# One graph-attention layer and one quantised layer on one core: front part with joined adjacency rows, f32 turns of x, score columns by TensorE, and an order of steps of its own for each engine

## The chip, the cores and the metric

The kernel runs on 1 core of one Trainium2 chip. The metric is the device time of a run in microseconds (us). Before the change the median of 3 runs is 669.71 us (668.64 to 670.41). TensorE (PE; its weight loads are listed as PEld), VectorE (DVE), ScalarE (ACT), GpSimd (POOL) and SyncE (SP, which here only issues transfers) run their own instruction streams and meet at semaphores.

## The reference

```python
h = jnp.maximum(_layernorm(x, axis=-1), 0.0)
x = x + _L0_gnn_ref(h, adj, L0_gnn_W_seq, L0_gnn_a1, L0_gnn_a2, L0_gnn_W_out, L0_gnn_b_out)
h = jnp.maximum(_layernorm(x, axis=-1), 0.0)
x = x + _L1_gnn_ref(h, adj, L1_gnn_adj_scaling_factor, L1_gnn_weight, L1_gnn_wgt_alpha, L1_gnn_act_alpha, L1_gnn_act_alpha2)
...
seq = (x @ W_seq).reshape(N, H, DH)
score1 = jnp.einsum('nhd,d->hn', seq, a1)
score2 = jnp.einsum('nhd,d->hn', seq, a2)
scores = score1[:, :, None] + score2[:, None, :]
scores = jax.nn.leaky_relu(scores, negative_slope=ALPHA)
scores = scores + (1.0 - adj)[None, :, :] * MASK_VAL
attn = jax.nn.softmax(scores, axis=-1)
hidden = jnp.einsum('hij,jhd->ihd', attn, seq).reshape(N, D_IN)
hidden = hidden @ W_out + b_out
return jax.nn.elu(hidden)
...
support_q = _act_quant(support, act_alpha2, bit)
support_delta = act_alpha2 / (2 ** bit - 1)
output = jnp.matmul(adj / adj_scaling_factor, support_q / support_delta)
```

N is 2048 nodes, D_IN 512, H 16 heads of DH 32. The last lines belong to the second layer, which the change leaves alone; it reads the turned adjacency again.

## The kernel before

The 2048 rows are 16 tiles of 128 (NT). The kernel has three stages, one after the other, and the change concerns the first.

**Front part** (stage A, from `for t in range(A_STEPS)` on each engine: POOL L376, ACT L437, DVE L620, PE L876). For each row tile t it loads 256 KB of x and 1 MB of adjacency (SP, L263 and L265), takes the layer norm (DVE L614, L618; POOL L326 to L335), writes relu(norm) twice, as f16 (ACT L444) and as f32 (L445), and POOL subtracts the two to get a low f16 half (L389). PE turns (transposes) both halves, 8 instructions of 128x128 (L890); DVE copies them out (L650). The adjacency tile is cast to f16 with its row sums (ACT L453), gets 1 added to empty rows (DVE L642, L644), and PE turns it in 16 instructions (L899); ACT (L462) and DVE (L653) write the two halves into `adjT`, one byte per entry. From the turned halves PE makes the tile of `seq` (12 matmuls of 512 columns, L911, kept by DVE at L634) and 32 score columns (12 matmuls, L871, kept by DVE at L638). The score columns of the weight are W_seq times a1 and a2, made by DVE (L584, L591) and POOL (L343). Every engine does the same steps of each tile in an order fixed by the loop, each wait in place.

Scores of four tiles at a time are turned (L881, f32), copied out (ACT L458) and stored to DRAM (SP L278). When all are stored, each head's row is loaded back, broadcast to 128 partitions (`row_load`, L281). DVE and ACT prepare exponentials (L665 to L686, L464 to L470).

**Stage B** goes head by head: ACT makes 11 or 12 of 16 mask tiles (L497), DVE the others (L720) and the AND with `adjT` (L728), PE multiplies masks and values (L939, L943), DVE collects (L737 to L757) and stages the next head's values (L764 to L769). A head's mask slot is shared by every second head. The front part's buffers lie in the same `region` as the masks, and the masks of heads 0 and 1 other than the first group wait for `region_left` (PE, L921).

**Stage C** (W_out, the second layer, output) begins at about 530 us and is not touched.

## Time and profile before

| | us |
|---|---|
| median of 3 runs | 669.71 |
| profiled execution | 669.74 |
| its span, first to last instruction | 668.0 |
| busy: PE / DVE / ACT / POOL | 573.3 / 552.9 / 498.0 / 104.5 |
| ACT's first mask of head 0 (L497) | 118.43 |

The span is what the profiler sees; 1.74 us of the profiled execution lie outside it. Busy time is a sum of durations; neighbouring instructions of one engine overlap a little, so the distance between two starts is a better price than a duration. The granted clock of TensorE is written as a share of full speed: 1.00 is 2.4 GHz, 0.50 is 1.2 GHz.

### The profile page before, as it was taken

To read this page: it belongs to the slowest core of one execution; us is meant where nothing else is said; L and a number is where in the kernel's file an instruction comes from. 1 tells how busy PE (TensorE), PEld (TensorE's weight loads), DVE (VectorE), ACT (ScalarE), POOL (GpSimd) and SP (SyncE) were. 2 spreads that over 40 slices of the span, in tenths; PEclk is the share of its full clock that TensorE was granted. 3 is DMA by queue.
4 is the path that set the end of the run, shared out by engine and by line. 5 is a ranking of instruction groups with operands and counts; after the bars stand their busy time and mean duration, and the time that the engine had idled before them with its cause. 6 is when DMAs were issued, how large, how long until landed. Compare 5 with 4: busy or idle time off the path is not lost.

```text
span 668.0 us, 21657 instructions
## 1 busy us (share of the span) xinstructions
PE 573.3 (86%) x9669; PEld 480.3 (72%) x9669; DVE 552.9 (83%) x698; ACT 498.0 (75%) x376; POOL 104.5 (16%) x179
## 2 busy tenths in 40 slices
PE   0379995395999989989999999899889889999998
PEld 0245563395999989989899999899889734444443
DVE  3699996579999998999998999989997469996322
ACT  3469992999999999999989998997910267886000
POOL 2455650200000000000100400000000145542000
PEclk9989999598999989999989999999999999999999
DMA  7367871110011011211011011011006100000222
GB/s 232 147 220 242 291 277 50 82 66 31 36 66 45 24 67 46 86 66 64 5 66 67 3 65 66 4 66 66 3 2 217 40 0 2 1 2 1 94 79 79
DMA packets 14529, 51.18 MB, mean 77 GB/s; under 512 B 2273, under 2 KB 2529, under 8 KB 10337
## 3 DMA queue, kind: packets, MB, share of 16 engines
q1 hardware_dynamic: 14432, 49.72, 21.0%
q8 instruction: 82, 1.34, 0.8%
q14 instruction: 15, 0.11, 0.1%
HBM read 45.39 MB, written 4.33 MB: 74 GB/s over the span
## 4 chain that ended last, share of the span: by engine, by line
DVE 44%; PE 28%; ACT 10%; issue 10%; DMA 4%; POOL 2%; SPq 1%; DVEq 0%; POOLq 0%; ACTq 0%
DVE region L728 13%; PE bank L939 10%; DVE region L720 8%; PE bank L956 8%; ACT region L497 8%; PE bank L943 5%; DVE sums L737 5%; DMA region<-in_x 3%; PE bank L911 3%; DVE sums L750 2%; DVE region L814 2%; DVE vtmp L764 2%; DVE vparts L846 1%; DVE lnst L816 1%; DVE region L826 1%
## 5 line engine op out<-in xcount | busy, mean ns | idle before, releaser
L939 PE MATMUL bank<-vparts,region 128*128 128x132 f16 x4096 | 374.1, 223 | 42.1 <-DVE sums L737 26.0
L939 PEld LDWEIGHTS bank<-vparts,region 128*128 128x128 fp8e4 x4096 | 369.5, 98 | 45.8 <-issue 45.6
L943 PE MATMUL bank<-vparts,adjT 128*128 128x66 f16 x4096 | 373.4, 194 | 1.3 <-issue 1.3
L943 PEld LDWEIGHTS bank<-vparts,adjT 128*128 128x128 fp8e4 x4096 | 367.4, 99 | 0.4 <-issue 0.4
L497 ACT ACTIVATE region<-s1row,sharps 128x2048 fp8e4<-128x2048 f32 x184 | 349.4, 1989 | 16.1 <-DMA s1row<-s_rows 12.4
L728 DVE TENSOR_TENSOR region<-region,adjT 128x2048 uint32<-128x2048 uint32 x64 | 146.4, 2288 | 12.6 <-ACT region L497 11.5
L720 DVE TENSOR_SCALAR region<-s1row,negs 128x2048 uint8<-128x2048 f32 x72 | 91.4, 1279 | 0.6 <-DMA s1row<-s_rows 0.6
L737 DVE TENSOR_REDUCE sums<-bank 128x132 f32<-128x264 f32 x128 | 49.4, 425 | 19.2 <-PE bank L943 19.2
L956 PE MATMUL bank<-region,adjT 128*128 128x512 f16 x256 | 56.1, 379 | 0.0
L956 PEld LDWEIGHTS bank<-region,adjT 128*128 128x128 fp8e4 x256 | 25.0, 98 | 30.2
L911 PE MATMUL bank<-region,vtmp 128*128 128x512 f16 x192 | 44.8, 383 | 0.0
L1007 PE MATMUL bank<-wout,region 128*128 128x512 f16 x192 | 44.1, 379 | 0.0
L419 POOL TENSOR_TENSOR vparts<-seqh,vparts 128x512 f16<-128x512 f32 x16 | 18.3, 1144 | 153.8 <-ACT vparts L512 153.8
L512 ACT ACTIVATE vparts<-seqh 128x512 f16<-128x512 f32 x16 | 9.9, 622 | 42.5 <-DVE seqh L757 42.5
L851 DVE SCALAR_TENSOR_TENSOR s1row<-bank,fscale,region 128x512 f32<-128x512 f32 x16 | 11.7, 750 | 35.1 <-PE bank L956 35.1
L890 PE MATMUL bank<-identh,region 128*128 128x128 f16 x128 | 10.7, 231 | 32.2 <-POOL region L389 32.1
L890 PEld LDWEIGHTS bank<-identh,region 128*128 128x128 f16 x128 | 8.2, 103 | 36.5 <-issue 28.2
L453 ACT ACTIVATE region<-region 128x2048 f16<-128x2048 f32 x16 | 30.3, 1897 | 5.0 <-DMA region<-in_adj 5.0
L1007 PEld LDWEIGHTS bank<-wout,region 128*128 128x128 f16 x192 | 18.6, 98 | 21.5
L911 PEld LDWEIGHTS bank<-region,vtmp 128*128 128x128 f16 x192 | 17.9, 99 | 19.5 <-issue 1.1
L538 ACT ACTIVATE region<-bank 128x1024 f16<-128x1024 f16 x16 | 16.4, 1023 | 13.2 <-PE bank L984 13.2
L389 POOL TENSOR_TENSOR region<-region 128x512 f16<-128x512 f32 x16 | 21.9, 1369 | 10.9 <-issue 10.5
(129 smaller groups left out, 555.0 us busy)
## 6 DMA issues: line engine op xcount, KB each, us to landing
region<-in_adj SPq DMA_DIRECT2D x16, 1024.0 KB, 5.9
s1row<-s_rows SPq DMA_DIRECT2D x16, 1024.0 KB, 4.6
region<-in_x SPq DMA_DIRECT2D x16, 256.0 KB, 3.3
region<-in_x SPq DMA_DIRECT2D x4, 1024.0 KB, 9.7
out_x<-s1row SPq DMA_DIRECT2D x16, 256.0 KB, 2.0
region<-in_L_gnn_W_seq SPq DMA_DIRECT2D x1, 1024.0 KB, 8.3
vparts<-in_L_gnn_W_out SPq DMA_DIRECT2D x1, 1024.0 KB, 8.3
vparts<-in_L_gnn_weight SPq DMA_DIRECT2D x1, 1024.0 KB, 5.2
```

Source lines behind the costliest of these rows:

```text
L389: pool.tensor_tensor(h16[:, t % 2, 1], hf[:, t % 2], h16[:, t % 2, 0], ALU.subtract).then_inc(hlow_ready, 1)
L453: act.activation(adjb[:, b, :], adjf[:, b, :], ACT.Copy, accum_out=deg[:, t:t + 1]).then_inc(adj_cast, 1)
L497: act.activation(masks[:, h % SLOTS, key, :], s1row[:, h % SLOTS, :], ACT.Sigmoid, bias=sharps[:, key, h:h + 1], scale=SHARP, saturate=Fal ...
L720: dve.tensor_scalar(masks8[:, h % SLOTS, key, :], s1row[:, h % SLOTS, :], negs[:, key, h:h + 1], float(ONE8), ALU.is_ge, ALU.mult).then_in ...
L728: dve.tensor_tensor(masksw[:, h % SLOTS, tiles], masksw[:, h % SLOTS, tiles], adjTw[:, tiles], ALU.bitwise_and).then_inc(masks_ready, 1)
L737: dve.tensor_reduce(sums[:, h % 2, QB * b:QB * (b + 1)].rearrange("p q a c -> p (q a) c"), bank[b][:, 0:QB * HC].rearrange("p (k l c) -> p ...
L890: ins = pe.transpose(bank16[u % 2][:, part * KC + c, :], h16[:, u % 2, part, c * P:(c + 1) * P], identh[:])
L911: ins = pe.matmul(bank[2 + u % 2][:], hT[:, u % HB, a, c, :], wseq16[:, c, b, 0:D], start=c == 0 and n == 0, stop=c == KC - 1 and n == 2)
L939: pe.matmul(bank[b][:, q * HC:(q + 1) * HC], masks[:, j % SLOTS, key, tile], vparts[:, j % 2, key, :], start=key == 0 and q == 0, stop=Fal ...
L943: ins = pe.matmul(bank[b][:, q * HC + 2 * C:(q + 1) * HC], adjT8[:, key, tile], vparts[:, j % 2, key, 2 * C:HC], start=False, stop=key == ...
L956: ins = pe.matmul(bank[t % 8][:], adjT8[:, jt, t * P:(t + 1) * P], supq[:, jt, :], start=jt == 0, stop=jt == NT - 1)
L1007: ins = pe.matmul(bank[2 + u % 2][:], hidT[:, u % 2, a, c, :], wout16[:, c, b, :], start=c == 0 and n == 0, stop=c == KC - 1 and n == 2)
```

## The change

- **Adjacency.** A transfer brings 2 MB: 256 rows, two neighbouring rows (2p, 2p+1) in partition p. DVE packs them into one f16 number, first row + 256 x second row (`pack`, 8 times), ACT sums the first row (`degrees`, 8), DVE derives both empty-row flags and adds them (`fix_empty`). PE turns the packed tile: 8 x 16 instructions instead of 16 x 16. ACT alone writes the result, as 16-bit numbers (`keep_adjacency`, 16 instructions); its two bytes are the two neighbouring columns of `adjT`.
- **x.** Loaded in four transfers of 1 MB into `s1row`. One f32 relu per tile (ACT), PE turns the f32 tile (4 instructions, `transpose_h`), ACT writes the high f16 half out of PSUM (`high_halves`), DVE the low half (`low_halves`). POOL no longer subtracts, and its layer-norm scalars have 8 buffers instead of 2.
- **Weight.** PE turns W_seq in f32 (16 instructions) and multiplies it by block columns of a1 and a2 (16 instructions, `score_columns`); the maximum over partitions goes over PE. The vectors a1, a2 come in by 8 small transfers from ACT's queue.
- **seq** is kept by ACT (`keep_seq`) and no longer by DVE. Scores are kept by DVE four tiles at a time.
- **Order.** Tables give each step of each tile a step number from 0 to 25; each engine goes through the steps in its own order. The last scores come in step 21, the last `seq` tiles in step 24. ACT makes the first mask of head 0 at the start of step 25.
- **Behind the front part.** `region_left` is gone. The four 0.5 KB parameter loads stand behind the adjacency loads in SP's queue; W_out and b_out are loaded behind the first two head rows; then the empty-row flags go to DRAM and back, 2048 numbers of 4 bytes each way, ahead of the row of head 2. `stage_values` is called for 12 and 4 tiles for head 0, and its first product is two instructions for every head.

```diff
+        adjf = carve(4 * N).rearrange("p (b r n) -> p b r n", b=2, r=2)
+        packed = wout16[:].rearrange("p c l n -> p (c l n)").rearrange("p (b n) -> p b n", b=2)
+        xs = s1row[:].rearrange("p b (t n) -> p b t n", t=4)
...
+        TURN_STEPS = [0, 0, 2, 3, 3, 4, 5, 7, 8, 8, 10, 13, 15, 15, 16, 19]
...
+        SEQ_STEPS = [1, 2, 3, 6, 7, 9, 9, 14, 15, 17, 20, 21, 23, 23, 24, 24]
...
+        KEEP_STEPS = [2, 7, 10, 11, 13, 22, 24, 25]
...
+            sp.dma_start(wseq, w_seq.rearrange("(c p) n -> p c n", p=P)).then_inc(wseq_in, 16)
+            def x_load(c):
+                if c >= 2:
+                    sp.wait_ge(h_ready, 4 * c - 4)
+                sp.dma_start(xs[:, c % 2], x.rearrange("(c t p) n -> c p t n", p=P, t=4)[c]).then_inc(x_in[c % 2], 16)
+            def adj_load(t):
                 if t >= 2:
-                    sp.wait_ge(h_ready, t - 1)
-                    sp.dma_start(xs[:, t % 2, :], x[t * P:(t + 1) * P, :]).then_inc(x_in[t % 2], 16)
-                    sp.wait_ge(adj_cast, t - 1)
-                sp.dma_start(adjf[:, t % 2, :], adj[t * P:(t + 1) * P, :]).then_inc(adj_in[t % 2], 16)
-                if t == 1:
-                    for a, v in enumerate((a1, a2)):
-                        sp.dma_start(arow[:, a, :], v.rearrange("(a n) -> a n", a=1).broadcast_to((P, DH))).then_inc(arow_in, 16)
-                    for n, v in (("adj_sf", adj_sf), ("wgt_alpha", wgt_alpha), ("act_alpha", act_alpha),
-                                 ("act_alpha2", act_alpha2)):
-                        sp.dma_start(pc(n), v.broadcast_to((P, 1))).then_inc(par_in, 16)
+                    sp.wait_ge(adj_packed, t - 1)
+                    sp.wait_ge(adj_deg, t - 1)
+                sp.dma_start(adjf[:, t % 2], adj.rearrange("(t p r) n -> t p r n", p=P, r=2)[t]).then_inc(adj_in[t % 2], 16)
...
+            x_load(0)
+            x_load(1)
+            for t in range(NP):
+                adj_load(t)
+                if t == X_BEHIND[0]:
+                    x_load(2)
+                if t == X_BEHIND[1]:
+                    x_load(3)
+            for n, v in (("adj_sf", adj_sf), ("wgt_alpha", wgt_alpha), ("act_alpha", act_alpha), ("act_alpha2", act_alpha2)):
+                sp.dma_start(pc(n), v.broadcast_to((P, 1))).then_inc(par_in, 16)
...
-            sp.dma_start(wstage3, w_out.rearrange("(c p) n -> p c n", p=P)).then_inc(wout_in, 16)
...
             for c in range(NT // 4):
                 store_s1(c)
             sp.wait_ge(s1_stored, 16 * NT)
             for h in range(SLOTS):
                 row_load(h)
+            sp.wait_ge(wa_ready, 1)
+            sp.dma_start(wstage3, w_out.rearrange("(c p) n -> p c n", p=P)).then_inc(wout_in, 16)
+            sp.dma_start(brow[:], b_out.rearrange("(a n) -> a n", a=1).broadcast_to((P, D))).then_inc(brow_in, 16)
+            sp.wait_ge(empty_done, 2 * NP)
+            sp.dma_start(empty_dram.rearrange("(t p r) -> p t r", p=P, r=2), pairs[:], allow_slow_non_contiguous=True
+                         ).then_inc(empty_stored, 16)
+            sp.wait_ge(empty_stored, 16)
+            sp.dma_start(empty[:], empty_dram.rearrange("(t p) -> p t", p=P), allow_slow_non_contiguous=True
+                         ).then_inc(empty_in, 16)
...
+            def degrees(t):
+                act.wait_ge(adj_in[t % 2], 16 * (t // 2 + 1))
+                if t >= 1:
+                    act.wait_ge(adj_deg, t)
+                act.activation(wqflat, adjf[:, t % 2, 0, :], ACT.Copy, accum_out=deg[:, t:t + 1]).then_inc(adj_deg, 1)
...
+            def high_halves(t):
+                act.wait_ge(hTp_ready, t + 1)
+                if t >= HB:
+                    act.wait_ge(seqp_ready, t - HB + 1)
+                    act.wait_ge(scorep_ready, t - HB + 1)
+                act.activation(hT(t)[:, 0].rearrange("p c n -> p (c n)"), bank[t % 2][:], ACT.Copy).then_inc(hT_high, 1)
...
+            def keep_adjacency(t):
+                for half, (full, done) in enumerate(((adjp_lo, adjT_lo), (adjp_hi, adjT_hi))):
+                    act.wait_ge(full, t + 1)
+                    act.activation(adjT16[:, 8 * half:8 * half + 8, t * P:(t + 1) * P], bank16[5 + half], ACT.Copy, scale=MONE
+                                   ).then_inc(done, 1)
...
+            for a, v in enumerate((a1, a2)):
+                for i in range(4):
+                    act.dma_start(blocks[i * DH:(i + 1) * DH, a, i:i + 1], v.rearrange("(d o) -> d o", o=1)).then_inc(arow_in, 16)
+            weights_high()
+            relu(0)
+            relu(1)
+            keep_wseqT()
+            first = list(act_tiles(0, 0))
+            for s in range(A_STEPS):
+                if s == A_STEPS - 1:
+                    act.wait_ge(s1row_in[0], 16)
+                    act.wait_ge(negs_ready, 2)
+                    mask(0, first[0])
...
+            for key in first[1:]:
+                mask(0, key)
...
+            def low_halves(t):
+                dve.wait_ge(hT_high, t + 1)
+                dve.tensor_tensor(hT(t)[:, 1].rearrange("p c n -> p (c n)"), bank[t % 2][:],
+                                  hT(t)[:, 0].rearrange("p c n -> p (c n)"), ALU.subtract).then_inc(hT_ready, 1)
...
+            def pack(t):
...
+                    dve.wait_ge(adjp_hi, t - 1)
+                dve.scalar_tensor_tensor(packed[:, t % 2], adjf[:, t % 2, 1], PAIR, adjf[:, t % 2, 0], ALU.mult, ALU.add,
+                                         accum_out=dsum[:, t:t + 1]).then_inc(adj_packed, 1)
...
+                                  ).then_inc(empty_done, 1)
...
+                link(dve.scalar_tensor_tensor(fixes[:, t:t + 1], pairs[:, t, 1:2], PAIR, pairs[:, t, 0:1], ALU.mult, ALU.add))
+                dve.tensor_scalar(packed[:, t % 2], packed[:, t % 2], fixes[:, t:t + 1], None, ALU.add).then_inc(adj_fixed, 1)
...
+            statistics(0)
...
+            for s in range(A_STEPS):
+                for c in at_step(S1T_STEPS, s):
+                    keep_scores(c)
...
+                for t in at_step(LOW_STEPS, s):
+                    low_halves(t)
+                for t in at_step(PACK_STEPS, s):
+                    pack(t)
+                if s == WA_STEP + 1:
+                    split_score_columns()
+                for t in at_step(PACK_STEPS, s):
+                    fix_empty(t)
+                for t in at_step(STAT_STEPS, s):
+                    statistics(t)
...
-                dve.tensor_tensor(vtmp[:, h % 2], seqh[:, :, h, :].unsqueeze(1).to_broadcast([P, 2, NT, C]),
-                                  expab[:, :, :, h].unsqueeze(3).to_broadcast([P, 2, NT, C]), ALU.mult).then_inc(scaled, 1)
...
+                for a in range(2):
+                    ins = dve.tensor_tensor(part[:, a], seqh[:, tiles, h, :],
+                                            expab[:, a, tiles, h].unsqueeze(2).to_broadcast([P, count, C]), ALU.mult)
+                ins.then_inc(scaled, 1)
...
                     own_masks(h, g)
+                    if h == 0 and g == 0:
+                        dve.wait_ge(seqp_ready, NT)
+                        dve.wait_ge(seq_done, NT)
+                        stage_values(0, slice(MOST, NT))
...
+            def transpose_h(t):
...
+                for c in range(KC):
+                    ins = pe.transpose(bank[t % 2][:, c * P:(c + 1) * P], hf[:, t % 2, c * P:(c + 1) * P], identf[:])
+                ins.then_inc(hTp_ready, 1)
...
+            def transpose_adjacency(t):
...
+                    for j in range(8):
+                        key = 8 * half + j
+                        ins = pe.transpose(bank16[5 + half][:, j, :], packed[:, t % 2, key * P:(key + 1) * P], identh[:])
+                    ins.then_inc(full, 1)
...
+            for j in range(KC):
+                for c in range(KC):
+                    ins = pe.transpose(bank[3 + j][:, c * P:(c + 1) * P], wseq[:, c, j * P:(j + 1) * P], identf[:])
+            ins.then_inc(wT_full, 1)
...
+                for c in range(KC):
+                    for j in range(KC):
+                        ins = pe.matmul(columns[:, c, :, 4 * j:4 * j + 4], wseqT[:, j, c * P:(c + 1) * P], blocks[:],
+                                        start=True, stop=True)
+                ins.then_inc(wa_full, 1)
...
+            pe.matmul(bank[7][:, 0:P], pc("ws_part").to_broadcast([P, P]), identf[:], start=True, stop=True
+                      ).then_inc(ws_max_ready, 1)
+            for s in range(A_STEPS):
+                for u in at_step(SCORE_STEPS, s):
+                    scores(u)
+                for t in at_step(TURN_STEPS, s):
+                    transpose_h(t)
+                for c in at_step(S1T_STEPS, s):
+                    transpose_scores(c)
+                if s == WA_STEP:
...
+                for t in at_step(ADJ_STEPS, s):
+                    transpose_adjacency(t)
```

PE's end of the front part, before. One tile's turns of x (L890), of adjacency (L899), scores (L871) and `seq` (L911) follow each other; L881 is the turn of four tiles' scores, and L921 releases `region_left`.

```order
L890 MATMUL bank<-identh,region 128x128 x8
L899 MATMUL bank<-identh,region 128x128 x16
L871 MATMUL bank<-region,vtmp 128x32 x12
L911 MATMUL bank<-region,vtmp 128x512 x12
L881 MATMUL bank<-identf,s 128x128
L890 MATMUL bank<-identh,region 128x128 x8
L899 MATMUL bank<-identh,region 128x128 x16
L911 MATMUL bank<-region,vtmp 128x512 x12
L871 MATMUL bank<-region,vtmp 128x32 x36
L911 MATMUL bank<-region,vtmp 128x512 x12
L881 MATMUL bank<-identf,s 128x128
L921 MATMUL bank<-identf 128x128
```

And now its last rows (L1019 turns x, L995 scores, L1037 turns scores, L1009 `seq`, L1031 adjacency):

```order
L1019 MATMUL bank<-identf,region 128x128 x4
L1009 MATMUL bank<-region,vtmp 128x512 x12
L995 MATMUL bank<-region,sums 128x32 x24
L1037 MATMUL bank<-identf,s 128x128
L1009 MATMUL bank<-region,vtmp 128x512 x12
L1031 MATMUL bank<-identh,wout 128x128 x16
L1009 MATMUL bank<-region,sums 128x512 x24
L1031 MATMUL bank<-identh,wout 128x128 x16
L1009 MATMUL bank<-region,sums 128x512 x24
```

The turn of the last scores stood behind everything; it has moved ahead of five `seq` tiles and two adjacency turns.

ACT at the end of its front part now (L514 copies turned scores, L508 writes adjacency, L502 keeps `seq`, L519 to L525 the exponentials, L529 masks):

```order
L514 ACTIVATE s1T<-bank 128x128
L508 ACTIVATE adjT<-bank 128x8x128 x2
L502 ACTIVATE seqh<-bank,par 128x16x32
L519 ACTIVATE expab<-expab 128x512
L521 ACTIVATE uvals<-uvals 128x512
L525 ACT_TABLE_LOAD
L525 ACTIVATE par<-par 128x1
L508 ACTIVATE adjT<-bank 128x8x128 x2
L502 ACTIVATE seqh<-bank,par 128x16x32 x2
L529 ACTIVATE region<-s1row,sharps 128x2048
L508 ACTIVATE adjT<-bank 128x8x128 x2
L502 ACTIVATE seqh<-bank,par 128x16x32 x2
```

Before, the exponentials stood last, right ahead of the masks; now four adjacency writes and four `seq` writes come behind them, and the first mask stands ahead of the last two of each.

SP's queue behind the adjacency loads, now:

```order
L298 DMA region<-in_adj 128x4096 x4
L309 DMA par<-in_L_gnn_adj_scaling_factor 128x1
L309 DMA par<-in_L_gnn_wgt_alpha 128x1
L309 DMA par<-in_L_gnn_act_alpha 128x1 x2
L316 DMA s_rows<-s1T 16x128 x16
L319 DMA s1row<-s_rows 128x2048 x2
L328 DMA vparts<-in_L_gnn_W_out 128x4x512
L329 DMA brow<-in_L_gnn_b_out 128x512
L331 DMA empty_rows<-pairs 128x8x2
L334 DMA empty<-empty_rows 128x16x1
L319 DMA s1row<-s_rows 128x2048 x6
```

The parameter loads stood behind the second adjacency load before, W_out and b_out ahead of the stores of scores; the two transfers of flags (L331, L334) are new.

## Rows read from the trace of the kernel before

**Rows 1.** Windows view, two stretches: length, busy us per engine (instructions), clock, DMA share, GB/s.

```profile
core 0: us, PE busy (x) PEld busy (x) DVE busy (x) ACT busy (x) POOL busy (x), PEclk, DMA share, GB/s
60.00:100.00 40.00, 38.84 (x445) 25.47 (x444) 37.47 (x73) 38.46 (x47) 22.93 (x34) 1.00 0.80 287
162.00:530.00 368.00, 344.81 (x7601) 342.41 (x7598) 344.31 (x360) 312.38 (x169) 11.09 (x9) 0.98 0.15 54
```

**Rows 2.** Chain of waits, 97 to 102 us: start us, us, engine, tile, line.

```profile
97.38 0.89 PE bank L899 x16
98.27 0.29 PE bank L871 x12
98.56 2.60 PE bank L911 x12
101.16 0.11 PE bank L881
101.27 0.45 PE bank L890 x8
```

**Rows 3.** Timeline of ACT, one row tile: start us, us, instruction.

```profile
63.91 0.80 ACT L444 ACTIVATE region<-region,lnnm,lnrs 128x512 f16<-128x512 f32 x1
64.62 0.80 ACT L445 ACTIVATE region<-region,lnnm,lnrs 128x512 f32<-128x512 f32 x1
65.32 1.90 ACT L453 ACTIVATE region<-region 128x2048 f16<-128x2048 f32 x1
...
67.22 1.00 ACT L462 ACTIVATE adjT<-bank 128x1024 uint8<-128x1024 f16 x1
```

**Rows 4.** Timeline of SP's queue: two loads of x, six tiles apart.

```profile
61.23 0.33 SPq L263 DMA_DIRECT2D region<-in_x  x1
...
87.71 0.33 SPq L263 DMA_DIRECT2D region<-in_x  x1
```

**Rows 5.** Timeline of ACT at the end of the front part.

```profile
110.72 0.28 ACT L458 ACTIVATE s1T<-bank 128x128 f32<-128x128 f32 x1 [7.49 <-PE bank L881]
112.73 0.63 ACT L464 ACTIVATE expab<-expab 128x512 f32<-128x512 f32 x1 [1.74 <-DVE expab L675]
...
115.19 0.20 ACT L470 ACTIVATE par<-par 128x1 f32<-128x1 f32 x1
118.43 13.35 ACT L497 ACTIVATE region<-s1row,sharps 128x2048 fp8e4<-128x2048 f32 x7 [3.04 <-DMA s1row<-s_rows]
```

**Rows 6.** Timeline of DVE, last mask step of head 1.

```profile
162.18 2.29 DVE L728 TENSOR_TENSOR region<-region,adjT 128x2048 uint32<-128x2048 uint32 x1 [0.83 <-ACT region L497]
```

**Rows 7.** Timeline of SP's queue at the start: first load of x, load of W_seq.

```profile
0.72 0.39 SPq L257 DMA_DIRECT2D region<-in_x  x1
...
1.64 0.43 SPq L259 DMA_DIRECT2D region<-in_L_gnn_W_seq  x1
```

**Rows 8.** DMA issues: size of each, median us from issue to landing.

```profile
region<-in_L_gnn_W_seq SPq DMA_DIRECT2D x1, 1024.0 KB, 8.3
...
par<-in_L_gnn_act_alpha SPq DMA_DIRECT2D x2, 0.5 KB, 12.4
```

**Rows 9.** Line 301, four loads of 1 MB of x in stage C.

```profile
DMA to landing us min/median/max: 5.8/9.7/11.5
```

**Rows 10.** Timeline of TensorE's weight loads around one f32 turn.

```profile
100.79 0.14 PEld L881 LDWEIGHTS bank<-identf,s 128*128 128x128 f32 x1
101.00 0.54 PEld L890 LDWEIGHTS bank<-identh,region 128*128 128x128 f16 x8
```

**Rows 11.** Group of line 547: busy us, mean ns.

```profile
L547 ACT ACTIVATE vparts<-bank,par 128x512 f32<-128x512 f32 x16 | 10.9, 679 | 2.3 <-PE bank L996 2.2
```

**Rows 12.** Groups of DVE's instructions by line and form: busy us, mean ns.

```profile
L764 DVE TENSOR_TENSOR vtmp<-seqh,expab 128x1056 f32<-128x1056 f32 x16 | 20.0, 1252 | 0.1
L653 DVE TENSOR_SCALAR adjT<-bank 128x1024 uint8<-128x1024 f16 x16 | 19.4, 1215 | 1.0 <-PE bank L899 1.0
...
L634 DVE TENSOR_SCALAR seqh<-bank,par 128x512 f32<-128x512 f32 x16 | 11.6, 727 | 4.7 <-PE bank L911 4.4
...
L753 DVE TENSOR_TENSOR comb<-sums 128x528 f32<-128x528 f32 x15 | 10.6, 708 | 0.5
```

**Rows 13.** Windows view, the stretch with the lowest clock of the front part.

```profile
38.00:42.00 4.00, 3.42 (x27) 2.64 (x28) 3.94 (x9) 3.77 (x5) 1.00 (x3) 0.63 0.45 135
```

514 lines of the change are left out of this document (255 added, 259 removed).

## The prediction

> **What bounds the kernel now.** I read the windows view first. Between 60 and 100 us PE, DVE and ACT are all busy over 93% at once (38.84, 37.47 and 38.46 of 40 us), so no engine alone is the limit there; in the head loop from 162 us on it is PE and DVE [rows 1]. Next the chain of waits for the front part. One tile costs PE 0.89 (adjacency) + 0.29 (scores) + 2.60 (`seq`) + 0.45 (x) = 4.23 us [rows 2]. ACT's timeline gives one tile as 0.71 + 0.70 (two relus) + 1.90 (cast and sum) + 0.90 (adjacency out; 1.00 less the 0.10 by which neighbours overlap) = 4.21 [rows 3]. The real period, from SP's queue, is (87.71 - 61.23) / 6 = 4.41 us [rows 4]: two engines of 4.2 in lockstep lose 4 to 5%. Last the end of the stage. ACT copies the last scores at 110.72 and begins the first mask at 118.43; seven masks take 13.35, so 1.91 each, and the second begins at 120.3 [rows 5]. At 162.18 the last step of head 1 still waits for ACT's mask [rows 6]. 23 masks from 118.43 on are 43.9 us and end at 162.3. So **ACT's masks carry the chain from the front part into the head loop**, and every us by which they begin earlier is a us of the total, unless the head loop loses it again (rivals 3 and 5).
>
> So the question is when ACT is free for masks, and whether the row of head 0 is there.
>
> **The start.** W_seq was the third load, issued at 1.64 [rows 7], and landed 8.3 us later [rows 8], at 9.9. It is now the first, at 0.7, and a first load of 1 MB took 5.8 in stage C [rows 9], which gives 6.5. I take 8, about the middle, since eight small transfers of ACT's queue run beside it. Then DVE's maximum over it (as long as another 128x2048 instruction, 2.29 [rows 6]), the exchange over PE and five small steps of 0.20 [rows 5]: ACT begins at 11.5. Weight halves, two relus and the four copies of the turned weight, then one high and one low half, let PE begin its first `seq` near 19. The small transfers are hidden: nobody reads the blocks before step 3.
>
> **PE from 19 us on.** 16 x 2.60 = 41.6 for `seq`; 16 x 0.29 = 4.6 for scores; 8 x 0.89 = 7.1 for adjacency, half of before [rows 2]. New are f32 instructions: 14 tiles x 4 turns, 16 block products, 4 turns of scores, 76 in all. On the chain an f32 turn costs 0.11 [rows 2]. Its weight load alone shows 0.14, and from its start to the next load 0.21 [rows 10]. I take 0.11, the only row in which the load is hidden as it will be in a row of turns: 8.4 us; 0.21 would be 7.6 more and is the upper bound. Sum 61.7, so PE could end at 80.7, and the last `seq` tile is kept at 81.4.
>
> **ACT from 11.5 on.** 16 relus x 0.70 = 11.3; 8 sums x 1.90 = 15.2; 32 adjacency writes were 16 plus DVE's 16, now 16 x 0.90 = 14.4 [rows 3]. High halves and `seq` are 32 instructions of 128x512 out of PSUM, 0.68 each by the nearest such row [rows 11], less 0.10: 18.6; four weight copies 2.3; two weight halves 1.8; four copies of scores 0.7; the exponentials 2.7, unchanged (112.73 to 115.4) [rows 5]. Sum 67.0, so 78.5; the one early mask of 1.91 stands before the second, so the second mask could begin at 80.4. PE and ACT, summed apart, come to the same place, 81.
>
> **DVE, POOL and the transfers.** DVE loses 19.4 of adjacency writes and 11.6 of keeping `seq` [rows 12]; eight packs, at 2.29 like the other instruction that reads two full 128x2048 tiles [rows 6], add 18.3, and the low half replaces a copy. It ends some 10 us below PE: not the bound, though each pack sits ahead of a low half that PE waits for. POOL keeps its scalars alone. The loads are 22 MB; 287 GB/s at a share of 0.80 [rows 1] is 359 at full share, or 61 us: hidden, but only if each pair of rows is given back in time.
>
> **Waits.** No sum sees them. Before, 4 to 5% of 4.2 us per tile were lost; on 67 us that is 3. Now three engines and the loads lie within some 10 us of each other, the adjacency buffers (two, of 2 MB) need both DVE and ACT to come free, and PE's adjacency turn in step 21 waits for an ACT write in step 22. I take 7 us, with 0 and 14 as the bounds. The second mask then begins at 88 instead of 120.3: **32.3 us saved**.
>
> **The row of head 0.** From the last copy of scores to the first mask passed 7.7 us (110.72 to 118.43) [rows 5]. The last scores now come 5 x 2.60 + 2 x 0.89 = 14.8 us ahead of PE's end. With PE's end near 87 they are turned near 72, and the row is there near 80. ACT wants it ahead of its first mask and its last four writes (2 x 0.90 + 2 x 0.58), at 88 - 1.9 - 3.0 = 83. So 3 us are spare; if they went, the row would be what is late next.
>
> **What the head loop pays.** The first product of `stage_values` becomes two instructions of 528 elements: 2 x 0.708, less 0.10 overlap, against 1.252 [rows 12], 0.06 to 0.16 more, say 0.08, for the 14 heads in which DVE is on the chain: 1.2 us. W_out's later load and the moved scales are hidden: their readers come at head 1 and head 2, over 20 us later.
>
> **Sum** against the profiled execution: 669.74 - 32.3 + 1.2 = 638.6. The median is 669.71, the same for this purpose. I say **639 us**. A difference under 0.3% (2 us) would not be told from none.
>
> **Rivals.** (1) *Turns and hand-offs dearer*: f32 turns at 0.21. For it: the load view. Against: the chain. 638.6 + 7.6 = 646; with waits of 14 us, 653. (2) *The row of head 0 is late.* The four 0.5 KB loads took up to 12.4 us [rows 8] and stand ahead of the stores of scores. If one such time adds to the 7.7, the row comes at 92, 9 us after ACT wants it: 648. Against: the loads are issued at about 60 us, over 10 us ahead of the last scores. (3) *Slower: the flags block the row of head 2.* They go to DRAM and back as 2 x 2048 numbers of 4 bytes, and SP waits for the first transfer. Where: between the row of head 1, near 80, and the row of head 2, which is needed after 22 more masks, at 88 + 42 = 130. Cover 45 us after the row's own 5. Before, 128 numbers took up to 12.4 us [rows 8]. If 2048 take the same, nothing shows; if 16 times as long, 198 each. At four times, 50 each, head 2 would begin at 185: 638.6 + 55 = 694. It turns the sign once both together exceed 45 + 31 = 76 us. Against: the four small loads were issued one behind the other and landed close together, so their time is mostly fixed. The Trainium skill (DMA: Bandwidth & Descriptors, Rules for kernel authors) says that a strided last dimension becomes one descriptor per element and should be rearranged; no run here shows what 2048 cost. (4) *Slower: TensorE at 1.2 GHz.* Between 38 and 42 us, after a pause, the granted clock fell to 0.63 on the mean [rows 13]. All 61.7 us at half speed would give 700; half of them at half speed eat the gain. Against: from 60 to 100 us it was 1.00 with (0.89 + 0.45) / 4.23 = 32% of PE's time in turns [rows 1, 2], and now it is 15.5 of 61.7, 25%. The Trainium skill (TensorE: Matmul & The Clock Gate, PE-mode transpose) says that turns do not count as work for the clock; by that rule a front part with more turns would fall behind, and this one has fewer. The trace does not show the rule at work in that stretch. (5) *The change moves nothing*, because the head loop takes the time back: nothing in rows 6 speaks for it.
>
> **Chances.** Forecast (632 to 646) 0.65; dearer turns and hand-offs (646 to 653) 0.20; late row 0.08; flags 0.03; clock 0.02; nothing 0.02. Range: from 631, the sum with no waits, to 653, the sum with 0.21 per f32 turn and 14 us of waits. Faster 0.93, same 0.02, slower 0.05.
>
> **What would show it.** Right: ACT's second mask near 88; PE's `seq` of the last tile ending near 87; PE at a clock of 1.00 from 20 us on; the time from the second mask to the end as before, within 2 us. Each f32 turn at 0.11 from start to start. Wrong: ACT idle in front of its first mask (row late); PE waiting for adjacency loads; a gap of masks at head 2 (flags); a DVE that never waits in the front part (packs dearer than 2.29).

## The result and the profile after

The changed kernel takes 643.47 us (median of 4 runs, 641.62 to 648.18) against 669.98 beside it: a ratio of 0.962, interval 0.958 to 0.965. On a second occasion six runs gave 645.11 (643.03 to 650.67) against 671.01, 0.963 (0.959 to 0.967). The forecast was 639 us, its range 631 to 653. The profiled execution took 644.62, its span is 642.8.

The page after: busy time of each engine, then PE's tenths in 40 slices of 16 us, and TensorE's clock.

```profile
PE 572.9 (89%) x9526; PEld 478.6 (74%) x9526; DVE 527.8 (82%) x680; ACT 490.4 (76%) x381; POOL 84.0 (13%) x159
...
PE   3899959798898999799899999899798889999997
...
PEclk9799989899999999899999999899999889999999
```

PE is busy for 80% or more of the second to fifth slices, and the head loop begins in the sixth slice instead of the eighth. The end of the front part on ACT, where before the first mask began at 118.43 [rows 5]:

```profile
82.64 2.00 ACT L529 ACTIVATE region<-s1row,sharps 128x2048 fp8e4<-128x2048 f32 x1 [0.20 <-DMA s1row<-s_rows]
...
87.83 0.69 ACT L502 ACTIVATE seqh<-bank,par 128x512 f32<-128x512 f32 x1 [0.78 <-PE bank L1009]
88.42 9.56 ACT L529 ACTIVATE region<-s1row,sharps 128x2048 fp8e4<-128x2048 f32 x5
```

The second mask begins at 88.42 instead of 120.3, 31.9 us earlier, and its last wait is for PE's last `seq`. The row of head 0 held the first mask up by 0.20. DVE's last step of head 1, at 162.18 before [rows 6], has moved by the same 31.9 us:

```profile
130.26 2.29 DVE L835 TENSOR_TENSOR region<-region,adjT 128x2048 uint32<-128x2048 uint32 x1 [0.83 <-ACT region L529]
```

The run became only 25.1 us shorter. From that step to the end passed 505.8 us before and 512.6 after: **6.8 us are given back behind head 1** (6.7 in an expectation below, from rounded spans).

The 31.9 us have three parts, which PE's first and last `seq` tile separate. Before, these were:

```profile
32.87 2.75 PE L911 MATMUL bank<-region,vtmp 128*128 128x512 f16 x12
...
106.60 2.75 PE L911 MATMUL bank<-region,vtmp 128*128 128x512 f16 x12
```

Now the first begins at 20.32 and the last ends at 87.73 instead of 109.35. So 12.5 us lie ahead of the first tile, 9.1 in PE's row of work from the first tile to the last (67.4 instead of 76.5), and 10.3 between its end and the second mask (0.7 instead of 11.0).

The chain of waits of the front part after (start us, us, engine, tile, line):

```profile
6.28 3.65 PE bank L1044 x16
9.93 0.44 PE bank L1060 x2
...
20.32 4.64 PE bank L1009 x12
24.96 0.44 PE bank L1019 x4
25.40 2.59 PE bank L1009 x12
27.99 0.89 PE bank L1031 x16
28.88 0.88 PE bank L1019 x8
29.76 3.47 PE bank L1055 x32
33.23 2.61 PE bank L1009 x12
...
82.55 5.19 PE bank L1009 x24
```

Nearly everything between 20.32 and 87.74 is PE, which is busy for 66.7 of these 67.4 us. Four f32 turns take 0.44, 0.11 each, as forecast. The first `seq` tile takes 4.64 instead of 2.60, and the block products (L1055) are 32 instructions and 3.47 us, not 16 and 1.8. Windows of the same kernel (busy us of each engine, then the granted clock):

```profile
14.00:24.00 10.00, 5.91 (x17) 2.78 (x18) 7.24 (x14) 7.83 (x12) 6.65 (x13) 0.50 0.90 366
24.00:40.00 16.00, 16.00 (x156) 11.86 (x155) 13.33 (x27) 12.28 (x17) 7.62 (x13) 1.00 0.82 318
40.00:60.00 20.00, 19.86 (x217) 13.41 (x215) 18.18 (x39) 19.90 (x30) 9.35 (x21) 1.00 0.84 302
60.00:80.00 20.00, 19.44 (x182) 11.19 (x180) 16.02 (x38) 19.13 (x29) 0.52 (x1) 1.00 0.61 230
```

Behind PE's wait from 10.4 to 15.15 the clock is at 0.50, the lower of its two levels (1.2 GHz), until 24. From 40 to 80 us PE and ACT are both busy over 95%.

### The profile page after: what moved, and what is told of

Its sections match the earlier page's. It is cut to its first block, busy times and chain, and to the rows that moved or that the text cites. A ratio compares the mean times of both kernels' runs of the same rounds, so it can differ in the third digit from the quotient of the medians.

```text
span 642.8 us, 21312 instructions
## 1 busy us (share of the span) xinstructions
PE 572.9 (89%) x9526; PEld 478.6 (74%) x9526; DVE 527.8 (82%) x680; ACT 490.4 (76%) x381; POOL 84.0 (13%) x159
## 4 chain that ended last, share of the span: by engine, by line
PE 36%; DVE 28%; ACT 27%; issue 6%; DMA 2%; POOL 1%; DVEq 0%; ACTq 0%; POOLq 0%
ACT region L529 25%; PE bank L1096 10%; PE bank L1113 8%; DVE region L835 8%; PE bank L1009 6%; DVE region L827 5%; PE bank L1100 5%; DVE sums L844 3%; DVE vparts L973 2%; DVE region L941 1%; DVE lnst L943 1%; DVE region L953 1%; PE bank L1031 1%; PE bank L1164 1%; DVE sums L857 1%
## 5 line engine op out<-in xcount | busy, mean ns | idle before, releaser
L529 ACT ACTIVATE region<-s1row,sharps 128x2048 fp8e4<-128x2048 f32 x184 | 349.6, 1993 | 16.9 <-DMA s1row<-s_rows 13.8
L835 DVE TENSOR_TENSOR region<-region,adjT 128x2048 uint32<-128x2048 uint32 x64 | 146.4, 2288 | 10.4 <-ACT region L529 9.3
L1164 PE MATMUL bank<-wout,region 128*128 128x512 f16 x192 | 46.1, 391 | 0.0
L978 DVE SCALAR_TENSOR_TENSOR s1row<-bank,fscale,region 128x512 f32<-128x512 f32 x16 | 11.7, 749 | 35.1 <-PE bank L1113 35.1
L1009 PE MATMUL bank<-region,vtmp 128*128 128x512 f16 x96 | 23.9, 402 | 2.0 <-DVE vtmp L705 2.0
L878 DVE TENSOR_TENSOR vtmp<-seqh,expab 128x528 f32<-128x528 f32 (+2 forms) x34 | 21.4, 670 | 4.5 <-ACT seqh L502 4.3
L1009 PE MATMUL bank<-region,sums 128*128 128x512 f16 x96 | 21.5, 379 | 0.0
L857 DVE TENSOR_TENSOR sums<-sums,uvals 128x1056 f32<-128x1056 f32 (+1 forms) x17 | 20.6, 1212 | 0.6
L884 DVE TENSOR_TENSOR vparts<-vtmp,vparts 128x1056 f16<-128x1056 f32 (+2 forms) x17 | 20.3, 1194 | 0.6
L374 POOL TENSOR_TENSOR lnrs<-lnve,par 128x1 f32<-128x1 f32 x32 | 19.6, 614 | 2.7
## 6 DMA issues: line engine op xcount, KB each, us to landing
region<-in_x SPq DMA_DIRECT2D x4, 1024.0 KB, 10.4
```

The lines of the kernel that those rows point to most:

```text
L529: act.activation(masks[:, h % SLOTS, key, :], s1row[:, h % SLOTS, :], ACT.Sigmoid, bias=sharps[:, key, h:h + 1], scale=SHARP, saturate=Fal ...
L835: dve.tensor_tensor(masksw[:, h % SLOTS, tiles], masksw[:, h % SLOTS, tiles], adjTw[:, tiles], ALU.bitwise_and).then_inc(masks_ready, 1)
L857: dve.tensor_tensor(part, part, uvals[:, tiles, h, :].unsqueeze(3).to_broadcast([P, count, 2, C]), ALU.mult).then_inc(comb_mul, 1)
L878: ins = dve.tensor_tensor(part[:, a], seqh[:, tiles, h, :], expab[:, a, tiles, h].unsqueeze(2).to_broadcast([P, count, C]), ALU.mult)
L884: ins = dve.tensor_tensor(values[:, h % 2, :, 1, tiles], part, values[:, h % 2, :, 0, tiles], ALU.subtract)
L1009: ins = pe.matmul(bank[2 + u % 2][:], hT(u)[:, a, c, :], wseq16[:, c, b, 0:D], start=c == 0 and n == 0, stop=c == KC - 1 and n == 2)
```

## The experiments

The table gathers what they are read by, all from timelines in us: ACT's second mask; DVE's last step of head 1; from there to the last step of head 15, with the heads among them that vary; and from there to the end of the span. The heads that are left out differ by at most 0.4 us among the changed kernels, but for head 8 of the last one (24.6 instead of 24.1); head 2 takes 26.9 in the kernel before and 26.3 in all others.

| kernel | second mask | head 1 | heads 2-15 | head 3 | 5 | 7 | 9 | 13 | behind |
|---|---|---|---|---|---|---|---|---|---|
| before | 120.3 | 162.18 | 345.6 | 22.8 | 25.5 | 22.8 | 25.7 | 25.4 | 160.2 |
| before again | 118.4 | 160.26 | 345.0 | 22.8 | 25.0 | 22.8 | 25.5 | 25.6 | 160.6 |
| changed | 88.4 | 130.26 | 349.1 | 25.1 | 24.4 | 26.9 | 24.3 | 25.2 | 163.4 |
| changed again | 89.3 | 131.15 | 348.3 | 23.6 | 25.0 | 25.4 | 24.5 | 26.7 | 164.0 |
| turns twice | 93.8 | 135.60 | 355.2 | 23.6 | 28.3 | 22.9 | 28.5 | 28.6 | 163.0 |
| more ACT, DVE | 95.2 | 137.07 | 350.9 | 26.7 | 26.9 | 25.6 | 24.5 | 24.1 | 163.7 |
| early start | 87.3 | 129.13 | 349.6 | 23.6 | 25.3 | 25.3 | 26.3 | 25.8 | 163.4 |
| warm start | 88.3 | 130.16 | 356.1 | 23.6 | 28.4 | 22.9 | 29.8 | 28.2 | 161.0 |
| one product | 88.2 | 130.08 | 348.5 | 25.1 | 23.8 | 26.6 | 26.0 | 24.3 | 163.8 |
| plain order | 114.5 | 156.38 | 351.0 | 26.7 | 26.7 | 24.8 | 24.3 | 25.3 | 162.8 |
| split, early, warm | 84.6 | 126.45 | 353.6 | 23.6 | 27.4 | 22.9 | 28.4 | 28.2 | 160.2 |
| more DVE | 90.3 | 132.12 | 346.2 | 23.6 | 25.3 | 25.1 | 24.7 | 24.1 | 163.3 |
| tail filler | 89.4 | 131.19 | 352.6 | 26.8 | 25.8 | 25.3 | 24.6 | 26.9 | 160.7 |
| all joined | 84.3 | 126.11 | 354.9 | 23.5 | 28.0 | 22.8 | 29.0 | 28.3 | 160.4 |

Four of these profiles have the same front part (changed, changed again, one product, tail filler). Their second masks lie between 88.2 and 89.4, so a shift of 1 us is no more than this spread.

### What ends the front part

Every f32 turn of h twice:

```diff
-                for c in range(KC):
+                for c in 2 * list(range(KC)):
                     ins = pe.transpose(bank[t % 2][:, c * P:(c + 1) * P], hf[:, t % 2, c * P:(c + 1) * P], identf[:])
```

> TensorE turns every piece of h twice into the same bank: 64 more f32 turns of 0.11 us, 7.0 us more on TensorE in the front and nothing more on any other engine. That is about what the former f16 turns cost it. Theory (TensorE's row of work from its first sequence product sets the end of the front): ScalarE's second mask goes from 88.4 us to 94 to 96, and the run comes out near 650. Rival (VectorE's packing, ScalarE or the loads of the adjacency set it, and TensorE has spare time): second mask at 90 or earlier, the run within 2 us of the changed kernel.

655.53 us; second mask at 93.76, 5.3 later. Eight of the 64 turns stand ahead of the first `seq` tile, in a wait; the other 56, at 0.11, are 6.2 us. The clock did not fall ahead of the first `seq` tile here (2.76 us instead of 4.64) but behind the block products (4.12 instead of 2.61), so PE had about 6.2 - 1.9 + 1.5 = 5.8 us more, of which 5.3 arrived. The theory holds, 0.2 below its lower edge: PE's work passes on. The run came out 5 us above the 650 expected; its heads 5, 9 and 13 are long, as the last section of the experiments takes up.

More work on ACT and DVE, none on PE:

```diff
+                if t % 2 == 0:
+                    act.activation(wqflat, adjf[:, t % 2, 0, :], ACT.Copy).then_inc(more_act, 1)
...
+                if t % 2:
...
+                    dve.tensor_tensor(spare[:], bank[t % 2][:], hT(t)[:, 0].rearrange("p c n -> p (c n)"), ALU.subtract
+                                      ).then_inc(more_dve, 1)
```

> ScalarE sums the first row of every second pair a second time (4 times 1.9 us = 7.7 us), and VectorE takes the low half of every second tile a second time into a spare tile (8 times 0.69 us = 5.5 us). TensorE has nothing more to do. Theory (TensorE sets the end of the front): second mask at 88.4 to 90.5 us, since ScalarE and VectorE each have over 15 us of waits in the front. Rival (one of the two sets it): second mask 5.5 to 8 us later, at 94 to 96.

653.40 us; second mask at 95.22, 6.8 later: the theory that PE alone sets the end falls. PE was idle for 5.2 us between its first and last `seq` tile, instead of 0.7; 1.7 us more are a fall of the clock behind the block products (the next tile took 4.29). Then DVE's part alone:

> Only VectorE's extra work of the run with more work on ScalarE and VectorE: 8 low halves a second time into a spare tile, 5.5 us. Theory (there it was ScalarE, full from 40 to 80 us, that moved the second mask by 6.8 us; VectorE has 2 to 4 us of waits in each 20 us): second mask within 2.5 us of 88.4. Rival (VectorE's row of packs and low halves is as full as the others): 4 to 5.5 us later.

643.42 us; second mask at 90.27, 1.9 later, with 5.5 us more on DVE. PE's idle time grew by only 0.6; 1.5 us are the same fall of the clock (4.14 for that tile), which "tail filler", whose front part has nothing added, shows too (4.21). So, by difference, most of PE's waits in the run with both came with ACT's 7.7; ACT's part alone was not run. The windows of the run with both:

```profile
40.00:60.00 20.00, 18.47 (x190) 11.52 (x189) 17.66 (x34) 19.78 (x25) 7.81 (x18) 1.00 0.74 265
60.00:80.00 20.00, 16.36 (x167) 9.82 (x166) 14.71 (x30) 19.66 (x28) 0.13 (x1) 1.00 0.61 216
```

ACT stays at 19.7 of 20 us and PE falls to 16.36 (19.44 in the changed kernel): now ACT is the bound. The front part has two bounds at the same height, and DVE stands behind them with about 5 us to spare (an estimate: 5.5 added, 0.6 passed on).

### The start

The maximum of W_seq after 8 turns, the turned W_seq kept later:

```diff
             relu(1)
-            keep_wseqT()
...
                 for t in at_step(HIGH_STEPS, s):
                     high_halves(t)
+                if s == 0:
+                    keep_wseqT()
...
             for j in range(KC):
+                if j == 2:
+                    pe.wait_ge(ws_part_ready, 1)
+                    pe.matmul(bank[7][:, 0:P], pc("ws_part").to_broadcast([P, P]), identf[:], start=True, stop=True
+                              ).then_inc(ws_max_ready, 1)
...
-            pe.wait_ge(ws_part_ready, 1)
...
```

> TensorE takes the maximum of W_seq after 8 of the 16 turns of W_seq instead of after all of them, and ScalarE keeps the turned W_seq behind its first two high halves instead of ahead of them. The first sequence product, now at 20.3 us, should begin near 17: 1.3 us from the maximum and 2.0 us from the four copies. Theory (from the first sequence product on TensorE is the bound, so that its start passes on one to one): second mask at 85 to 86 us, 3 us earlier. Rival (the loads of the adjacency or VectorE's packing set it): second mask still at 87.5 or later.

And the start as it was, with products that keep PE busy:

```diff
+            FILLER = [40, 8, 18]
+            def filler(n):
+                for _ in range(n):
+                    pe.matmul(bank[2][:, 0:P], identh[:], identh[:], start=True, stop=True)
+            filler(FILLER[0])
...
+                    if s == 0:
+                        filler(FILLER[1 + t])
```

> TensorE is given products of the identity with itself that nobody reads: 40 ahead of the first turns of h, 8 between the two tiles' turns and 18 behind them, where it waited before. Theory (it is the granted clock of 0.50 from 14 to 24 us, after a wait of 5 us, that made the first 12 sequence products take 4.6 us instead of 2.6): the granted clock is 1.00 by 20 us, the first sequence tile takes 2.6 us and the second mask comes 2 to 3 us earlier, at 85.5 to 86.5. Rival (the products are slow because their operands come late, or ScalarE sets the pace there anyway): second mask within 1 us of 88.4.

643.89 and 649.00 us. The early start brought the first `seq` from 20.32 to 17.63, but the second mask only by 1.1 us, to 87.3, between theory and rival. The filler made the first `seq` tile take 2.76 instead of 4.64, so the fall of the clock had made it slow; yet the second mask did not move, which is the rival's number without its reason. Chain and windows of the run with the filler show where it went:

```profile
20.41 2.76 PE bank L1009 x12
...
26.20 0.89 PE bank L1031 x16
27.09 0.88 PE bank L1019 x8
27.98 3.47 PE bank L1055 x32
31.45 4.29 PE bank L1009 x12
```

```profile
28.00:32.00 4.00, 4.00 (x35) 3.64 (x36) 3.30 (x10) 3.49 (x6) 1.74 (x4) 0.99 1.03 397
32.00:35.00 3.00, 3.00 (x9) 1.08 (x8) 2.93 (x8) 0.81 (x1) 1.24 (x4) 0.50 0.94 350
35.00:40.00 5.00, 5.00 (x71) 3.66 (x70) 3.31 (x5) 3.83 (x5) 2.01 (x6) 0.96 0.37 144
```

PE did not pause here at all. Behind 5.2 us of adjacency turns, f32 turns and block products the clock fell to 0.50, and the next `seq` tile took 4.29 instead of 2.60: 1.7 us, as in the early start. In the changed kernel the same row, from 27.99 to 33.23, kept 1.00. (The 649.00 us come from the head loop, 356.1 us long.) The next run breaks the row up, with both starts:

```diff
-                if s == WA_STEP:
-                    score_columns()
+                if s == WA_STEP - 1:
+                    score_columns(range(0, 2))
+                if s == WA_STEP:
+                    score_columns(range(2, KC))
...
```

> Together: the earlier start, the filler products, and the 32 block products for the score columns in two halves with a sequence tile between them, 1.7 us each. In the two runs before, the start gained 2.7 us and the filler 1.9 us by the first sequence tile, and both lost 1.7 us again in the sequence tile behind the block products, at a granted clock of 0.50. Theory (the row of turns and block products there makes the clock fall once; broken up, it does not fall): granted clock 1.00 from 18 to 60 us, second mask at 84 to 85.5 us. Rival (ScalarE, busy over 95% of 40 to 80 us, sets the end of the front as much as TensorE): second mask at 86.5 or later, with TensorE waiting for ScalarE.

Second mask at 84.61, clock 1.00 from 18 us on: the front part is 3.8 us shorter. The first `seq` tile began 2.4 earlier and took 1.9 less, and the row behind it lost nothing, so 3.8 of 4.3 arrive. But the median is 645.33 (642.11 to 646.45; ratio to before 0.965, 0.962 to 0.968), not faster than the changed kernel. The head loop took 353.6 us instead of 349.1.

### The order

New operations, plain order (the other tables likewise):

```diff
-        TURN_STEPS = [0, 0, 2, 3, 3, 4, 5, 7, 8, 8, 10, 13, 15, 15, 16, 19]
+        TURN_STEPS = [0, 1, 2, 3, 4, 5, 6, 7, 8, 9, 10, 11, 12, 13, 14, 15]
...
-        ADJ_STEPS = [2, 5, 7, 11, 14, 15, 21, 23]
+        ADJ_STEPS = [2, 4, 6, 8, 10, 12, 14, 16]
...
-        KEEP_STEPS = [2, 7, 10, 11, 13, 22, 24, 25]
+        KEEP_STEPS = [2, 4, 6, 8, 10, 12, 14, 16]
```

> The new operations stay (joined adjacency rows, f32 turns, score columns on TensorE), but all engines go through the tiles in one plain order: tile t is turned, halved and kept at step t, multiplied at step t+1, and a pair of adjacency rows is packed at every second step and turned at the next. Theory A (the front is TensorE's and ScalarE's sum of work, and the order only decides a few waits): second mask within 5 us of the changed kernel's 88.4. Theory B (each engine's own order is what lets the two queues run full): TensorE waits in each step, second mask at 95 us or later.

671.97 us, no faster than before; second mask at 114.54: theory B holds. PE's last `seq` and ACT's first mask there:

```profile
102.02 2.75 PE L1009 MATMUL bank<-region,sums 128*128 128x512 f16 x12
```

```profile
112.06 2.00 ACT L529 ACTIVATE region<-s1row,sharps 128x2048 fp8e4<-128x2048 f32 x1 [5.06 <-DMA s1row<-s_rows]
...
114.54 7.67 ACT L529 ACTIVATE region<-s1row,sharps 128x2048 fp8e4<-128x2048 f32 x4
```

PE ends at 104.8 instead of 87.7, 17 us later. What it waited for between 15 and 90 us (total, times, longest):

```profile
PE bank L1009 <- ACT seqh L502: 6.4, 6, 1.5
...
PE bank L1037 <- DVE s L732: 4.3, 2, 2.2
```

The `seq` tiles wait for ACT to keep the one before, the turns of scores for DVE; in the changed kernel no such wait is over 0.4. In all PE was idle for 14.4 us between its first and last `seq` tile, instead of 0.7. The other 9 us are the rows: the last scores come behind everything again, and ACT waits 5.06 us for the row of head 0. The new operations alone, in this order, are worth 6 of the 32 us: PE's first `seq` came at 20.25, 12.6 earlier than in the kernel before, but its row took 84.5 us, 8.0 longer. Only one plain order was run.

### Where 6.8 us went

One product a head:

```diff
-                for a in range(2):
-                    ins = dve.tensor_tensor(part[:, a], seqh[:, tiles, h, :],
+                if count == NT:
+                    ins = dve.tensor_tensor(part, seqh[:, :, h, :].unsqueeze(1).to_broadcast([P, 2, NT, C]),
...
```

> From head 1 on, VectorE makes the two products of a head's values as one product of 1056 columns again, as in the kernel before, instead of two of 528. Theory (the two products cost 0.07 to 0.1 us more a head, all of it on the path while VectorE bounds the head loop): VectorE's steps of head 15 come 1.0 to 1.4 us earlier than in the changed kernel, apart from stretches in which TensorE's granted clock differs; that is too little to see in one run's time. Rival (the products are hidden, or cost what the single one did): no shift that grows with the heads.

644.17 us. The product is 1.25 against 1.32 for the two, and most heads whose length is fixed are 0.07 shorter. Over 14 heads that is the 1.0 us of the theory. The last step of head 15 came 0.8 earlier, with the variable heads in it.

The clock in the second stage (stage C), behind the head loop:

```diff
+                    if u in (0, 4):
+                        pe.wait_ge(evac_done, H * NB + 1 + u)
+                        for _ in range(30 if u == 0 else 24):
+                            pe.matmul(bank[u][:, 0:P], identh[:], identh[:], start=True, stop=True)
                     pe.wait_ge(hid_low, u + 1)
```

> The changed kernel with filler products on TensorE (30 behind the head loop, 24 ahead of the fifth turn of the second stage), whose results nobody reads, in the two waits behind which its granted clock fell in the changed kernel's profile (505 and 519 us). Theory (the second stage took 163.4 us instead of 160.3 because the clock fell there twice): from VectorE's last step of head 15 to the end 160 to 161 us, granted clock 1.00 there. Rival (the stage is longer for another reason that came with the change): 163 us or more.

Windows of the changed kernel, where the second stage begins, and then of the run with the filler (its stage begins 4.4 us later):

```profile
505.00:509.00 4.00, 3.11 (x15) 1.69 (x15) 1.77 (x3) 2.57 (x3) 1.25 (x2) 0.57 0.01 4
509.00:517.00 8.00, 7.76 (x48) 3.65 (x45) 3.71 (x7) 5.04 (x7) 2.38 (x4) 1.00 0.00 0
517.00:524.00 7.00, 4.33 (x21) 2.27 (x21) 4.95 (x8) 4.33 (x6) 4.83 (x9) 0.76 0.00 0
```

```profile
483.00:514.00 31.00, 29.22 (x566) 26.37 (x564) 15.87 (x28) 4.60 (x6) 3.77 (x3) 1.00 0.39 138
514.00:528.00 14.00, 12.42 (x95) 6.93 (x94) 9.43 (x17) 10.59 (x15) 7.49 (x14) 1.00 0.00 0
```

With the clock held, the stage takes 160.7 us instead of 163.4, near the 160.2 before the change, as the theory has it. But not all of this is the clock. ACT's first instruction of the stage, before the change, in the changed kernel and in the run with the filler:

```profile
529.05 1.15 ACT L512 ACTIVATE vparts<-seqh 128x512 f16<-128x512 f32 x2 [42.55 <-DVE seqh L757]
```

```profile
502.49 1.15 ACT L604 ACTIVATE vparts<-seqh 128x512 f16<-128x512 f32 x2 [44.08 <-DVE seqh L864]
```

```profile
505.59 1.15 ACT L604 ACTIVATE vparts<-seqh 128x512 f16<-128x512 f32 x2 [42.90 <-DVE seqh L864]
```

That is 21.3, 23.1 and 21.8 us behind DVE's last step of head 15 (507.73, 479.37 and 483.81). So 1.8 of the 3.2 us were lost ahead of the first fall of the clock (505.4). The run with the filler had lost only 0.5 by then, ahead of its first filler product (505.85), so the other 1.3 of its 2.8 us of gain were not the filler's doing. In this stretch of the changed kernel, 480 to 503 us, PE waited twice for nothing that the profile shows, which it calls "issue":

```profile
PE bank L1096 <- issue: 1.2, 1, 1.2
PE bank L1100 <- issue: 0.7, 1, 0.7
```

In the other two such waits were 0.3 and 0.4 in all. The remaining 1.4 us came behind the falls and went with the filler: these are shown to be the clock. (Without this filler, "warm start" had no fall of the clock near there, and its stage took 161.0.) The run itself took 646.26, since heads 2 to 15 took 352.6.

Both kernels once more:

> The kernel before once more, profiled, to see whether its later part is always as long as in its first profile: 345.6 us from VectorE's last step of head 1 to that of head 15, and 160.3 us from there to the end. Theory (TensorE's granted clock falls behind waits of some 3 us at the heads' borders and in the second stage, now here and now there, in either kernel): these two stretches differ from the first profile by 1 us or more, and the differences follow the granted clock. Rival (the change itself lengthens the later part by 6.7 us): 345.6 and 160.3 within 0.5 us.

> The changed kernel once more, with its profile and more times, beside the version that joins the improvements. Theory (the later part is a matter of where the clock falls): heads 2 to 15 take between 346 and 352 us and the rest 160 to 164, not the 349.1 and 163.4 of its first profile again; second mask at 88.4 within 0.3 us; median 642 to 645 us. Rival (the change lengthens the later part): 349 and 163.4 again.

667.71 us before, 645.11 after. My theory that the later part wanders from run to run in either kernel falls as it was put: before repeats within 0.6 us (345.0 and 160.6), and after does too in the sum (512.6, then 512.3). What changes inside is which heads are long: 3 and 7 in one profile, 7 and 13 in the other. The change does lengthen the later part: it took 505.8 and 505.7 us in the two profiles of before, and 509.5 to 518.1 in all twelve of changed kernels. All but 0.1 of the 2.0 us between the two runs of before lie in the front part: there PE's first `seq` began at 31.11 instead of 32.87, so against the second pair of profiles the second mask moved by 29.1 us and not by 31.9.

PE's waits from head 2 to head 15, before and in the changed kernel (total, times, longest):

```profile
PE bank L939 <- DVE sums L737: 20.9, 11, 3.6
PE bank L943 <- issue: 1.3, 1, 1.3
```

```profile
PE bank L1096 <- DVE sums L844: 21.6, 13, 3.1
PE bank L1096 <- issue: 6.0, 3, 3.0
```

The clock does not explain the longer heads: on the mean it was 0.98 before and 0.99 after in this stretch. What has grown is again the waits behind "issue". Two of them matter, 2.7 us in head 3 and 3.0 in head 7. From head 3 on neither profile of before has any, and each of the twelve of changed kernels has some. Head 7 takes 22.9 us without one, 25.3 with one of 3.0 at a clock of 1.00 throughout (changed again), and 26.9 with one of 3.0 and a fall of the clock (changed). So here such a wait cost about 2.5 us and a fall 1.6. Beside each of the 39 such waits over 0.8 us, from head 3 to the first 20 us of the second stage of the twelve profiles, a 16 KB transfer of instructions began, between 1.8 us before and 0.8 us after the wait's start (beside the 3 us waits for DVE at the heads' borders as well). Whether PE waited for it, and why only the changed kernels do, was not tested.

Everything joined:

> Joined: the earlier start, the filler products at the start, the block products in two halves, one product of 1056 columns a head, and the filler products in the second stage. Theory (3.8 us from the front, 1 us from the products, up to 3 us from the clock in the second stage, all passed on): second mask at 84.6 us, median 636 to 640 us. Rival (the head loop gives the front's gain back, as in the run with the first three, whose heads 2 to 15 took 353.7 us): median within 2 us of the changed kernel's.

Median 645.24 (642.10 to 646.60), second mask at 84.27: the rival holds. Against the changed kernel's profile the front part gains 4.2 us, the stage 3, the products 1, and heads 5, 9 and 13 lose 3.7, 4.7 and 3.1, of which heads 3 and 7 bring back 1.6 and 4.1. The border ahead of head 5's steps, in this run and then in the changed kernel:

```profile
196.00:200.00 4.00, 1.13 (x26) 0.98 (x23) 4.00 (x6) 4.00 (x4) 0.00 (x0) 1.00 0.02 4
200.00:207.00 7.00, 4.54 (x57) 4.44 (x58) 6.86 (x10) 7.00 (x4) 0.00 (x0) 0.56 0.42 154
```

```profile
202.00:206.00 4.00, 1.34 (x31) 1.19 (x28) 4.00 (x7) 4.00 (x4) 0.00 (x0) 1.00 0.02 4
206.00:220.00 14.00, 13.21 (x295) 13.09 (x296) 13.76 (x16) 14.00 (x8) 0.00 (x0) 1.00 0.23 79
```

PE waits 3 us for DVE's evacuation in both. In one the clock then falls to 0.56 on the mean, and PE stands idle for 2.5 of the 7 us, 2.2 of them behind "issue"; in the other the clock stays at 1.00, there is no such wait, and the head takes 24.4 us instead of 28.0. Products to bridge that wait were not tried: all eight PSUM banks hold unread sums there.

## Why the prediction was right, and where it was not

**What bounds, and the saving: right.** "ACT's masks carry the chain from the front part into the head loop" holds: second mask and last step of head 1 moved by the same 31.9 us, and 32.3 were forecast. PE's last `seq` ended at 87.7 (near 87 forecast), the second mask came at 88.42 (88). That the saving fits within 0.4 us is partly luck: against the second pair of profiles it is 29.1, because the front part of before wandered by 1.9.

**The terms behind it were off and balanced.** W_seq landed at 6.1, not 8; yet the first `seq` began at 20.32, not 19. One reason is that PE turns W_seq (3.65 us) ahead of the exchange of its maximum, a term that the start did not have: the early start, with half of these turns behind the exchange and the turned W_seq kept later, began at 17.63. The block products cost 3.47 and not 1.8, each being two instructions. "Clock of 1.00 from 20 us" was wrong: 2.0 us in the first tile. PE's row from 20.32 to 87.74 is 67.4; the summed 61.7, with 1.7 and 2.0 added, is 65.4. That leaves 2.0, of which 0.7 is idle time of PE. The 7 us put down to waits paid for all four (1.3, 1.7, 2.0 and 2.0); that these add up to 7 is luck.

**Rivals 1 and 4**: the f32 turn is at the lower bound, 0.11, and the clock's fall cost 2 us, not half of the front part.

**PE and ACT at the same place: right**, and the two runs with added work show it. Calling the waits small rests on the order: the plain one costs 26 us. No term of the sum priced that; "two engines of 4.2 in lockstep" was the only hint.

**The row of head 0** was there at 82.6, needed at 82.4: 3 us of cover were forecast, 0.2 were missing. In the plain order rival 2 did happen, at 5 us.

**The flags** (rival 3) on SP's queue:

```profile
78.64 0.84 SPq L331 DMA_DIRECT2D empty_rows<-pairs  x1
90.33 0.38 SPq L334 DMA_DIRECT2D empty<-empty_rows  x1
110.80 0.33 SPq L319 DMA_DIRECT2D s1row<-s_rows  x1
```

The store landed after 11.7 us and the load after 2.9, far from the 76 together that would have turned the sign; the row of head 2 was issued at 110.80, when its masks let it. The Trainium skill (DMA: Bandwidth & Descriptors, Rules for kernel authors) says that a strided last dimension becomes one descriptor per element. The load agrees: between 89 and 95 us the profile has 2064 packets, all under 512 B. The store, whose two neighbouring flags lie together, had fewer, 1104 of that size from 78 to 89.5 us, and yet took longer. The price was small beside the cover. The argument against this rival, that the four small loads "landed close together", was a loose reading: by their issue and their time to landing they came in over some 5 us.

**The step that failed** is "the time from the second mask to the end as before, within 2 us", and rival 5 with its 0.02 ("nothing in rows 6 speaks for it"). A fifth of the gain was given back: 6.8 us. 1.0 is the term of `stage_values` (1.2 forecast). 3.2 are the second stage: 1.4 of them came behind falls of the clock, and the run that held the clock shows this part; 1.8 came ahead of them, beside 1.9 us of waits of PE for which the profile names no cause. The other 2.6 are a balance in the head loop: heads 3 and 7 are 6.2 us longer than the products explain, with such waits of 2.7 and 3.0 us and one fall of the clock, and heads 2, 5, 9 and 13 are 3.6 shorter. No run removed these waits, so that part is only argued. What they wait for, and what decides at which border the clock falls, stays open. With 6.8 in place of 1.2, and 31.9 in place of 32.3, the sum is the measured 644.6, as it must be: both numbers are read from the same two profiles.

## What to carry to other kernels

Where two engines are full, price the order of the steps, not only the work: here the same instructions in a plain order gave back 26 of 32 us. A gain at the front is a gain of the total only as far as later stages keep their own time, so forecast those too. To find what they lose, compare them instruction by instruction, before any cause is named: here the clock looked guilty of more than it had done. Look for waits for which the profile names nothing (2.5 us in head 7) and for half-speed products behind waits (1.6 us there). Before giving an engine the next 4 us, measure whether the stage behind keeps them; here it did not.
